# The score products of a graph attention layer, from three split products to one plain fp32 product

## The chip, the cores and the metric

The kernel runs on one core of one Trainium2 chip. The metric is the device time of one launch in microseconds; three runs of the kernel before gave 2661.98, 2662.58 and 2664.06, and their median, 2662.58 us, is the time before. One more execution was taken with the hardware profiler; the trace and every row below are from that one.

The engines are named as in the profile: TensorE (PE, with its weight loads as PEld), VectorE (DVE), ScalarE (ACT), GpSimd (POOL) and SyncE (SP).

## The reference, cut to what matters

Four graph layers run one after the other on 10000 nodes of 512 features, with 5000 edges that go from a node `src` to a node `dst`. The third is the graph attention (GAT) layer, which alone is touched here. For each edge and each of 8 heads of 64 features it needs a score from the two rows at the edge's ends:

```
h = (x @ W.T).reshape(n, 8, 64)
e_src = einsum('ehd,hd->eh', h[src], a_src)
e_dst = einsum('ehd,hd->eh', h[dst], a_dst)
e = leaky_relu(e_src + e_dst, 0.2) * (1 + et_emb[edge_type]) * edge_weight
```

Then come a softmax over the edges that share a receiver, the sum of `h[src]` weighted by it, a residual and a layer norm. `h[src]` is also the value row of the edge. Of the receiving row only the 8 numbers `e_dst` are needed; they are the row of `x` times a 512x8 table, which is `W` contracted with `a_dst`.

## The kernel before, in words

The program is a sequence of phases; each has its own buffers and semaphores and ends with a barrier of all engines. The edges were sorted beforehand into 40 tiles (`ET`) of 128 slots (`P`). `edge_products` handles the tiles of one layer; it is called for two other attention layers (with `attention` true) and for the GAT layer as `gat2` (with `attention` false, names that begin with `gat_` in the trace). What is told here is the GAT call.

Each engine runs its own program, written out by hand in program order, with waits on semaphores between the engines. A tile is a `step`, and the second half of a step (`t.back(1)`) works on the tile before. Four tiles are written out and the rest run as a loop of ten turns of four.

- GpSimd gathers two tiles of 128 rows by index: the sending rows into `xo` and the receiving rows into `xk`, in rings of four buffers. A buffer is free once TensorE has turned its tile. In between GpSimd computes the edge gains (`add_type`).
- TensorE turns both tiles with four 128x128 transposes each into PSUM (`ps_t`, two buffers for each). Then, for the tile before, it makes the values (`W.product`, line 624) and the receiving scores (line 1471).
- ScalarE copies the two turned tiles from PSUM to SBUF as `hi` (line 1409), in the type fp32r; a product of two fp32r blocks is one weight load and one matmul in the trace. VectorE subtracts `hi` from the turned tile and stores the rest as `lo` (line 1370). A product in the source is thus three instructions for each of four blocks (`KC`) of 128 features: hi x hi, hi x lo, lo x hi.
- The values are such a product with 512 columns (12 instructions). ScalarE copies them from PSUM to SBUF (line 1421), VectorE multiplies them by `a_src` (line 1387), reduces each head (line 1389) and adds TensorE's receiving scores (line 1392).
- The receiving scores are such a product of the receiving tile with the dot table, 8 columns (12 instructions, line 1471).

Before the first tile TensorE makes the dot table from plain fp32 operands (lines 1431 and 1432: 16 products in the source), ScalarE copies it as `dhi` (line 1400) and VectorE makes `dlo` (line 1363); TensorE waits for that before the first transposes.

Of the kernel before, what the change touches and what calls it, by code (L numbers as in the profile page):

```python
# [7 lines left out]
F32 = mybir.dt.float32  # L8
F32R = mybir.dt.float32r
BF16 = mybir.dt.bfloat16  # L10
I32 = mybir.dt.int32
ACT = mybir.ActivationFunctionType
ALU = mybir.AluOpType
X = mybir.AxisListType.X

P = 128
N, D, E = 10000, 512, 5000
H, DH, DFF, NTYPE = 8, 64, 64, 8
KC = D // P
# [1224 lines left out]
def edge_products(nc, s, order, name, table, w_other, w_key, values, scores, dots=None, gain=None, shifted=None):  # L1244
# [3 lines left out]
    attention = dots is None  # L1248
    with phase(nc, name) as f:
# [3 lines left out]
        G = 2 if attention else 4  # L1253
        xo, xk = f.sb("xo", [P, G, D]), f.sb("xk", [P, G, D])
        prod = f.sb("prod", [P, 2, D])
        part = {(w, h): f.sb(f"x_{w}_{h}", [P, 2, D], F32R) for w in "ok" for h in ("hi", "lo")}
        ps_t = {(w, b): f.psum(f"t{w}{b}", [P, D]) for w in "ok" for b in range(2)}
        g_other = [f.sem(f"g_other{b}") for b in range(G)]
        g_key = [f.sem(f"g_key{b}") for b in range(G)]
        turned, hi_done, lo_done, v_done, v_read = (f.sem(n) for n in ("turned", "hi_done", "lo_done", "v_done", "v_read"))  # L1260
# [5 lines left out]
        if attention:  # L1266
            q = f.sb("q", [P, 2, D])
            ps_q, ps_k, ps_v = f.psum("q", [P, D]), f.psum("k", [P, D]), f.psum("v", [P, D])
            q_done, k_done, q_read, k_read = (f.sem(n) for n in ("q_done", "k_done", "q_read", "k_read"))
        else:  # L1270
            ps_v, ps_s = f.psum("v", [P, D]), f.psum("s", [P, D])
            w_nat = f.sb("w_nat", [P, KC * D])
            acol, arow = f.sb("acol", [P, KC]), f.sb("arow", [P, D])
            blocks = f.sb("blocks", [P, KC, H])
            part_s = f.sb("part_s", [P, 2, H])
            multiplied, reduced = f.sem("multiplied"), f.sem("reduced")
            emb, pick, term = f.sb("emb", [P, NTYPE * H]), f.sb("pick", [P, ET]), f.sb("term", [P, ET * H])
            emb_loaded, gained = f.sem("emb_loaded"), f.sem("gained")
            dhi, dlo = f.sb("dhi", [P, KC * H], F32R), f.sb("dlo", [P, KC * H], F32R)
            ps_d = f.psum("d", [P, D])  # L1280
            d_loaded, blocks_ready, d_done, d_hi, d_lo = (f.sem(n) for n in ("d_loaded", "blocks_ready", "d_done", "d_hi", "d_lo"))

        @f.block.sync
        def _(sp):
# [70 lines left out]
        @f.block.vector  # L1355
        def _(dve):
            W.split_lo(nc, dve, first)
            if not attention:
                dve.wait_ge(d_loaded, 48)
                nc.vector.tensor_tensor(blocks[:], s.heads, acol[:].unsqueeze(2).to_broadcast([P, KC, H]),  # L1360
                                        ALU.mult).then_inc(blocks_ready, 1)
                dve.wait_ge(d_hi, 1)
                nc.vector.tensor_tensor(dlo[:], ps_d[:, 0:KC * H], dhi[:].bitcast(F32), ALU.subtract).then_inc(d_lo, 1)

            def step(t):
                if t.exists(ET):
                    b = t.slot(2)
                    for j, w in enumerate("ok"):
                        dve.wait_ge(hi_done, 2 * t.m + 1 + j)
                        nc.vector.tensor_tensor(part[w, "lo"][:, b, :], ps_t[w, b][:], part[w, "hi"][:, b, :].bitcast(F32),  # L1370
                                                ALU.subtract).then_inc(lo_done, 1)
                    if t.known() and t.m == 0:
                        W.split_lo(nc, dve, rest)
                t = t.back(1)
                if t.exists(ET):
                    b = t.slot(2)
                    out = scores[:, bass.ts(t.m, H)]
                    if attention:
                        dve.wait_ge(q_read, t.m + 1)
                        dve.wait_ge(k_done, t.m + 1)  # L1380
                        nc.vector.tensor_tensor(prod[:, b, :], ps_k[:], q[:, b, :], ALU.mult).then_inc(k_read, 1)  # L1381
                        dve.wait_ge(k_read, t.m + 1)
                        nc.vector.tensor_reduce(out, prod[:, b, :].rearrange("p (h d) -> p h d", d=DH), X, ALU.add).then_inc(s_read, 1)
                    else:
                        v3 = prod[:, b, :].rearrange("p (h d) -> p h d", d=DH)
                        dve.wait_ge(v_read, t.m + 1)
                        nc.vector.tensor_tensor(prod[:, b, :], values[:, bass.ts(t.m, D)], arow[:], ALU.mult).then_inc(multiplied, 1)
                        dve.wait_ge(multiplied, t.m + 1)
                        nc.vector.tensor_reduce(part_s[:, b, :], v3, X, ALU.add).then_inc(reduced, 1)
                        dve.wait_ge(reduced, t.m + 1)  # L1390
                        dve.wait_ge(s_done, t.m + 1)
                        nc.vector.tensor_tensor(out, ps_s[:, 0:H], part_s[:, b, :], ALU.add).then_inc(s_read, 1)
            tiles(dve, ET, 1, step)

        @f.block.scalar
        def _(act):
            W.split_hi(nc, act, first)
            if not attention:
                act.wait_ge(d_done, 1)
                nc.scalar.activation(dhi[:], ps_d[:, 0:KC * H], ACT.Copy).then_inc(d_hi, 1)  # L1400

            def step(t):
                if t.exists(ET):
                    b = t.slot(2)
                    for j, w in enumerate("ok"):
                        act.wait_ge(turned, 2 * t.m + 1 + j)
                        if t.reuses(2):
                            act.wait_ge(v_done if attention else s_done, t.m - 1)
                        nc.scalar.activation(part[w, "hi"][:, b, :], ps_t[w, b][:], ACT.Copy).then_inc(hi_done, 1)  # L1409
                    if t.known() and t.m == 0:  # L1410
                        W.split_hi(nc, act, rest)
                t = t.back(1)
                if t.exists(ET):
                    b = t.slot(2)
                    if attention:
                        act.wait_ge(q_done, t.m + 1)
                        if t.reuses(2):
                            act.wait_ge(k_read, t.m - 1)
                        nc.scalar.activation(q[:, b, :], ps_q[:], ACT.Copy, scale=DH ** -0.5).then_inc(q_read, 1)
                    act.wait_ge(v_done, t.m + 1)  # L1420
                    nc.scalar.activation(values[:, bass.ts(t.m, D)], ps_v[:], ACT.Copy).then_inc(v_read, 1)  # L1421
            tiles(act, ET, 1, step)

        @f.block.tensor
        def _(pe):
            if not attention:
                pe.wait_ge(d_loaded, 48)
                pe.wait_ge(blocks_ready, 1)
                for m in range(KC):
                    for k in range(KC):  # L1430
                        mm = pe.matmul(ps_d[:, m * H:(m + 1) * H], w_nat[:, k * D + m * P:k * D + (m + 1) * P], blocks[:, k, :],
                                       start=k == 0, stop=k == KC - 1)
                mm.then_inc(d_done, 1)
                pe.wait_ge(d_lo, 1)

            def step(t):
                if t.exists(ET):
                    b = t.slot(2)
                    for w, x, landed in (("o", xo, g_other), ("k", xk, g_key)):
                        pe.wait_ge(landed[t.slot(G)], 16 * t.turn(G) + 16)  # L1440
                        if t.reuses(2):
                            pe.wait_ge(lo_done, 2 * (t.m - 1))
                        transpose_tile(pe, ps_t[w, b], x[:, t.slot(G), :], s.ident).then_inc(turned, 1)
                t = t.back(1)
                if t.exists(ET):
                    b = t.slot(2)
                    hi = {w: part[w, "hi"][:, b, :] for w in "ok"}
                    lo = {w: part[w, "lo"][:, b, :] for w in "ok"}
                    pe.wait_ge(lo_done, 2 * t.m + 2)
                    if attention:  # L1450
                        if t.reuses(1):
                            pe.wait_ge(q_read, t.m)
# [13 lines left out]
                    if not attention:  # L1466
                        if t.reuses(1):
                            pe.wait_ge(s_read, t.m)
                        for k in range(KC):
                            for j, (xp, wp) in enumerate(((hi, dhi), (hi, dlo), (lo, dhi))):  # L1470
                                mm = pe.matmul(ps_s[:, 0:H], xp["k"][:, bass.ts(k, P)], wp[:, bass.ts(k, H)],
                                               start=k == 0 and j == 0, stop=k == KC - 1 and j == 2)
                        mm.then_inc(s_done, 1)
            tiles(pe, ET, 1, step)

# [758 lines left out]
```

## Time and profile before

| | |
|---|---|
| median of three runs | 2662.58 us |
| profiled execution, its own time | 2660.44 us |
| its span | 2658.7 us |
| TensorE busy | 2200.2 us, 83% |
| VectorE busy | 1660.9 us, 62% |
| ScalarE busy | 1190.1 us, 45% |
| GpSimd busy | 1209.5 us, 45% |
| granted TensorE clock, mean | 0.905 |

The span is the time between the first and the last instruction of the profiled execution. Busy shares are over the whole span and mean little for one stage. A granted clock of 1.00 is 2.4 GHz, of 0.50 it is 1.2 GHz. Matmuls and weight loads are pipelined, so their records overlap: the pace is read from start to start. Lines are those of the kernel before.

### The profile page before, as it was taken

What the parts mean: (1) busy time and instruction counts of PE and PEld (TensorE: products, weight loads), DVE (VectorE), ACT (ScalarE), POOL (GpSimd) and SP (SyncE); (2) the same over time, 40 slices, a digit from 0 to 9 for tenths busy, and PEclk for the clock granted to TensorE, in tenths of its full rate; (3) what the DMA queues carried; (4) which work ended last, traced back from release to release, by engine and by line L of the source; (5) the groups of instructions that cost most, each with busy time, mean ns of one, the idle gap of its engine ahead of it and who ended that gap; (6) DMA issues with size and microseconds to landing.
All of it is one profiled execution on the core that took longest, in us unless ns stands there. A gap on an engine that the chain in (4) does not pass through costs nothing. (4 is left out here: it accounts for less than half of the span.)

```text
span 2658.7 us, 41768 instructions
## 1 busy us (share of the span) xinstructions
PE 2200.2 (83%) x10740; PEld 1715.2 (65%) x10740; DVE 1660.9 (62%) x4519; ACT 1190.1 (45%) x2587; POOL 1209.5 (45%) x1030
## 2 busy tenths in 40 slices
PE   4469959996999995996999859967567489999675
PEld 3347748885888884774777658855222178888554
DVE  8768859996223224553899835559699833233297
ACT  3123348996222222333899823324477632222155
POOL 3545327764445550003888645400799622112165
PEclk8689979998999997997999979979899889999855
DMA  2153347785555552115799643323799831211144
GB/s 90 7 175 123 107 151 246 244 246 189 175 177 170 175 183 88 64 59 167 213 267 263 184 141 105 107 69 138 253 362 361 312 118 57 62 55 56 64 164 145
DMA packets 212729, 420.76 MB, mean 158 GB/s; under 512 B 47100, under 2 KB 48860, under 8 KB 211872
## 3 DMA queue, kind: packets, MB, share of 16 engines
q1 hardware_dynamic: 156960, 275.05, 30.5%
q0 software_dynamic: 55680, 144.72, 18.9%
q8 instruction: 31, 0.51, 0.1%
q14 instruction: 58, 0.48, 0.1%
HBM read 284.28 MB, written 148.32 MB: 163 GB/s over the span
## 5 line engine op out<-in xcount | busy, mean ns | idle before, releaser
L642 POOL DMA_INDIRECT qkv_xo<-x_d,other_idx x80 | 76.7, 958 | 442.5 <-PE qkv_ps_tk L631 414.8
L1381 DVE TENSOR_TENSOR qkv_prod<-qkv_ps_k,qkv_q 128x512 f32<-128x512 f32 x80 | 55.3, 692 | 314.4 <-PE qkv_ps_k L624 314.4
L1872 POOL DMA_INDIRECT ffn_x<-edge_out_d,place x80 | 125.8, 1573 | 244.8 <-DMA ffn_x<-x_d 231.2
L1421 ACT ACTIVATE values<-qkv_ps_v 128x512 f32 (+1 forms) x80 | 47.8, 597 | 392.6 <-PE qkv_ps_v L624 392.6
L1059 PE MATMUL agg_ps_r<-agg_v,agg_sel 128*128 128x256 f32 x320 | 130.3, 548 | 71.3 <-DVE agg_a L1203 28.8
L642 POOL DMA_INDIRECT res_g<-edge_out_d,place x80 | 111.1, 1388 | 152.8 <-DMA res_shift<-in_gat_b 137.0
L1370 DVE TENSOR_TENSOR qkv_x_o_lo<-qkv_ps_to,qkv_x_o_hi 128x512 fp32r<-128x512 f32 x80 | 55.3, 691 | 178.2 <-ACT qkv_x_o_hi L1409 178.1
L1609 PE MATMUL res_ps_y<-res_x,packed 128*128 128x512 f32 x160 | 92.1, 659 | 81.1 <-DMA res_g<-edge_out_d,place 52.6
L941 ACT ACTIVATE agg_hi<-agg_ps_t 128x512 fp32r<-128x512 f32 x80 | 47.9, 598 | 226.1 <-PE agg_ps_t L631 226.1
L1666 POOL TENSOR_TENSOR sage_y<-sage_x,sage_half 128x512 f32<-128x512 f32 x80 | 103.7, 1296 | 83.6 <-ACT sage_z L696 66.4
L456 POOL DMA_INDIRECT table_d<-pay,slot x80 | 105.3, 1317 | 62.6 <-issue 62.3
L624 PE MATMUL agg_ps_o<-agg_w_hi,agg_hi 128*128 128x512 f32 x320 | 133.1, 416 | 0.6 <-DVE agg_lo L900 0.6
L624 PE MATMUL qkv_ps_q<-qkv_q_hi,qkv_x_k_hi 128*128 128x512 f32 x320 | 133.0, 415 | 0.0
L1059 PEld LDWEIGHTS agg_ps_r<-agg_v,agg_sel 128*128 128x128 f32 x320 | 75.8, 263 | 87.4 <-issue 29.5
L624 PE MATMUL sage_ps_o<-sage_wr_hi,sage_hi 128*128 128x512 f32 x320 | 132.0, 412 | 0.0
L1866 POOL TENSOR_TENSOR ffn_gained<-ffn_z,ffn_g 128x512 f32<-128x512 f32 x80 | 101.4, 1268 | 55.3 <-ACT ffn_z L1794 55.3
L624 PE MATMUL qkv_ps_q<-qkv_q_hi,qkv_x_k_lo 128*128 128x512 f32 x320 | 125.8, 393 | 0.0
L624 PE MATMUL agg_ps_o<-agg_w_hi,agg_lo 128*128 128x512 f32 x320 | 125.7, 393 | 0.0
L624 PE MATMUL sage_ps_o<-sage_wr_hi,sage_lo 128*128 128x512 f32 x320 | 125.6, 392 | 0.0
L624 PE MATMUL qkv_ps_q<-qkv_q_lo,qkv_x_k_hi 128*128 128x512 f32 x320 | 125.4, 392 | 0.0
L624 PE MATMUL sage_ps_o<-sage_wr_lo,sage_hi 128*128 128x512 f32 x320 | 125.3, 392 | 0.0
L624 PE MATMUL agg_ps_o<-agg_w_lo,agg_hi 128*128 128x512 f32 x320 | 125.3, 392 | 0.0
(355 smaller groups left out, 7296.0 us busy)
## 6 DMA issues: line engine op xcount, KB each, us to landing
edge_out_d<-agg_o SPq DMA_DIRECT2D x80, 256.0 KB, 2.0
sage_x<-in_x SPq DMA_DIRECT2D x80, 256.0 KB, 3.2
x_d<-sage_z SPq DMA_DIRECT2D x80, 256.0 KB, 2.7
qkv_nodes<-x_d SPq DMA_DIRECT2D x80, 256.0 KB, 3.0
xb_d<-qkv_nodes SPq DMA_DIRECT2D x80, 256.0 KB, 2.6
ffn_x<-x_d SPq DMA_DIRECT2D x80, 256.0 KB, 4.5
ffn_xb<-xb_d SPq DMA_DIRECT2D x80, 256.0 KB, 3.6
x_d<-ffn_z SPq DMA_DIRECT2D x80, 256.0 KB, 4.2
```

Source lines behind the costliest of these rows:

```text
L456: self.nc.gpsimd.indirect_dma_start(out=order.table, out_offset=bass.IndirectOffsetOnAxis(ap=order.slot_i[:, t.m:t.m + 1], axis=0), in_=or ...
L624: mm = pe.matmul(out, a[:, bass.ts(k, P)], b[name][:, bass.ts(k, w)], start=k == 0 and j == 0, stop=k == KC - 1 and j == 2)
L642: nc.gpsimd.indirect_dma_start(out=out, out_offset=None, in_=table, in_offset=bass.IndirectOffsetOnAxis(ap=idx[:, t.m:t.m + 1], axis=0)).t ...
L941: nc.scalar.activation(hi[:, b, :], ps_t[b][:], ACT.Copy).then_inc(hi_done, 1)
L1059: pe.matmul(self.sum_half(t, h), self.sel[:, r, :], self.v[:, r, self.half(h)], start=True, stop=True).then_inc(self.summed[h], 1)
L1370: nc.vector.tensor_tensor(part[w, "lo"][:, b, :], ps_t[w, b][:], part[w, "hi"][:, b, :].bitcast(F32), ALU.subtract).then_inc(lo_done, 1)
L1381: nc.vector.tensor_tensor(prod[:, b, :], ps_k[:], q[:, b, :], ALU.mult).then_inc(k_read, 1)
L1421: nc.scalar.activation(values[:, bass.ts(t.m, D)], ps_v[:], ACT.Copy).then_inc(v_read, 1)
L1609: mm = pe.matmul(out, s.ident, t, start=j == 0, stop=j == len(tiles_in) - 1)
L1666: nc.gpsimd.tensor_tensor(y[:, t9.slot(4), :], x[:, t9.slot(16), :], half[:, t9.slot(2), :], ALU.add).then_inc(y_done, 1)
L1866: nc.gpsimd.tensor_tensor(gained[:, b, :], z2[:, b, :], g2[:], ALU.mult).then_inc(gain_done, 1)
L1872: nc.gpsimd.indirect_dma_start(out=x[:, r, :], out_offset=None, in_=s.edge_out, in_offset=bass.IndirectOffsetOnAxis(ap=order.place[:, t.m: ...
```

## The change

In the GAT call the receiving rows are no longer split. ScalarE copies the turned receiving tile as plain fp32 into a new buffer `key_t` (two buffers), VectorE makes no `lo` of it, and the dot table stays whole as `dots_w`. TensorE makes one plain fp32 product for each of four blocks where there were three fp32r ones. The values are made as before. `LO` is the number of `lo` tiles per step: 2 for the attention layers, as before, and 1 for GAT. As `lo` no longer tells TensorE that the receiving tile was read, it waits for ScalarE's copies (`hi_done`) where it reuses PSUM and before the score products.

```diff
+        halves = [("o", "hi"), ("o", "lo")] + ([("k", "hi"), ("k", "lo")] if attention else [])
+        LO = len(halves) // 2
+        part = {(w, h): f.sb(f"x_{w}_{h}", [P, 2, D], F32R) for w, h in halves}
...
-            dhi, dlo = f.sb("dhi", [P, KC * H], F32R), f.sb("dlo", [P, KC * H], F32R)
+            dots_w, key_t = f.sb("dots_w", [P, KC * H]), f.sb("key_t", [P, 2, D])
...
# VectorE, setup and step
-                dve.wait_ge(d_hi, 1)
-                nc.vector.tensor_tensor(dlo[:], ps_d[:, 0:KC * H], dhi[:].bitcast(F32), ALU.subtract).then_inc(d_lo, 1)
...
-                    for j, w in enumerate("ok"):
+                    for j, w in enumerate("ok"[0:LO]):
...
# ScalarE, setup and step
-                nc.scalar.activation(dhi[:], ps_d[:, 0:KC * H], ACT.Copy).then_inc(d_hi, 1)
+                nc.scalar.activation(dots_w[:], ps_d[:, 0:KC * H], ACT.Copy).then_inc(d_copied, 1)
...
-                        nc.scalar.activation(part[w, "hi"][:, b, :], ps_t[w, b][:], ACT.Copy).then_inc(hi_done, 1)
+                        whole = part[w, "hi"] if attention or w == "o" else key_t
+                        nc.scalar.activation(whole[:, b, :], ps_t[w, b][:], ACT.Copy).then_inc(hi_done, 1)
...
# TensorE, setup and step
-                pe.wait_ge(d_lo, 1)
+                pe.wait_ge(d_copied, 1)
...
-                            pe.wait_ge(lo_done, 2 * (t.m - 1))
+                            pe.wait_ge(lo_done, LO * (t.m - 1))
+                            if not attention:
+                                pe.wait_ge(hi_done, 2 * (t.m - 1))
...
-                    pe.wait_ge(lo_done, 2 * t.m + 2)
+                    pe.wait_ge(lo_done, LO * t.m + LO)
...
+                        pe.wait_ge(hi_done, 2 * t.m + 2)
                         for k in range(KC):
-                            for j, (xp, wp) in enumerate(((hi, dhi), (hi, dlo), (lo, dhi))):
-                                mm = pe.matmul(ps_s[:, 0:H], xp["k"][:, bass.ts(k, P)], wp[:, bass.ts(k, H)],
-                                               start=k == 0 and j == 0, stop=k == KC - 1 and j == 2)
+                            mm = pe.matmul(ps_s[:, 0:H], key_t[:, b, bass.ts(k, P)], dots_w[:, bass.ts(k, H)],
+                                           start=k == 0, stop=k == KC - 1)
                         mm.then_inc(s_done, 1)
```

## Rows read from the trace of the kernel before

**Rows 1.** The page, span and busy time: us (share of the span) x instructions.

```profile
span 2658.7 us, 41768 instructions
PE 2200.2 (83%) x10740; PEld 1715.2 (65%) x10740; DVE 1660.9 (62%) x4519; ACT 1190.1 (45%) x2587; POOL 1209.5 (45%) x1030
```

**Rows 2.** Busy time by stretches: stretch, its length, engines, clock, DMA share, GB/s.

```profile
26.00:27.00 1.00, 0.38 (x2) 0.30 (x2) 0.49 (x3) 0.00 (x0) 0.00 (x0) 1.00 0.00 0
1555.00:1562.00 7.00, 6.83 (x32) 6.74 (x32) 0.00 (x0) 0.13 (x1) 2.04 (x4) 0.50 0.00 0
1562.00:1567.00 5.00, 4.65 (x19) 4.36 (x20) 2.58 (x5) 2.45 (x5) 1.61 (x2) 0.50 0.05 9
1567.00:1570.00 3.00, 3.00 (x16) 2.48 (x16) 0.38 (x1) 0.38 (x1) 2.30 (x3) 0.91 0.69 198
1570.00:1761.00 191.00, 191.00 (x1235) 171.59 (x1235) 108.35 (x193) 64.23 (x115) 82.27 (x90) 1.00 0.33 96
```

**Rows 3.** Groups, 1569 to 1763: busy us, mean ns | idle before, releaser.

```profile
L624 PE MATMUL gat_ps_v<-gat_v_lo,gat_x_o_hi 128*128 128x512 f32 x157 | 61.5, 391 | 0.0
...
L642 POOL DMA_INDIRECT gat_xo<-x_d,other_idx x34 | 32.9, 966 | 73.1 <-PE gat_ps_tk L631 68.8 <-POOL gain L1333 4.1 <-issue 0.2
...
L1387 DVE TENSOR_TENSOR gat_prod<-values,gat_arow 128x512 f32<-128x512 f32 x40 | 27.8, 695 | 76.7 <-ACT values L1421 76.7
...
L1421 ACT ACTIVATE values<-gat_ps_v 128x512 f32 (+1 forms) x40 | 23.9, 597 | 88.9 <-PE gat_ps_v L624 88.9
```

**Rows 4.** Timeline of two tiles, ScalarE's evictions of the values: start us, us.

```profile
1653.70 0.60 ACT L1421 ACTIVATE values<-gat_ps_v 128x512 f32 x1 [2.19 <-PE gat_ps_v L624]
...
1658.64 0.60 ACT L1421 ACTIVATE values<-gat_ps_v 128x512 f32 x1 [2.19 <-PE gat_ps_v L624]
```

**Rows 5.** Timeline of one tile on TensorE: start us, us.

```profile
1653.18 0.39 PE L624 MATMUL gat_ps_v<-gat_v_hi,gat_x_o_lo 128*128 128x512 f32 x1
1653.41 0.17 PE L1471 MATMUL gat_ps_s<-gat_dhi,gat_x_k_hi 128*128 128x8 f32 x1
1653.44 0.25 PE L1471 MATMUL gat_ps_s<-gat_dlo,gat_x_k_hi 128*128 128x8 f32 x1
...
1654.55 0.25 PE L1471 MATMUL gat_ps_s<-gat_dhi,gat_x_k_lo 128*128 128x8 f32 x1
1654.66 0.66 PE L631 MATMUL gat_ps_to<-packed,gat_xo 128*128 128x128 f32 x4
1655.16 0.60 PE L631 MATMUL gat_ps_tk<-packed,gat_xk 128*128 128x128 f32 x4
1655.51 0.48 PE L624 MATMUL gat_ps_v<-gat_v_hi,gat_x_o_hi 128*128 128x512 f32 x1
```

**Rows 6.** Line 1431, the dot table: ns min/median/max, first and last start us.

```profile
L1431 PEld LDWEIGHTS gat_ps_d<-gat_blocks,gat_w_nat x32: 288/333/333, 1554.8 to 1561.4; 128*128 128x128 f32 x32
```

**Rows 7.** Line 399, a plain fp32 product in an earlier stage.

```profile
L399 PEld LDWEIGHTS rank_ps_accd<-rank_scand,packed x2: 186/188/189, 26.2 to 26.3; 128*128 128x128 f32 x2
```

**Rows 8.** Line 1609, plain fp32 products of 512 columns in a later stage.

```profile
L1609 PE MATMUL res_ps_y<-res_g,packed x160: 592/592/1061, 1882.0 to 2106.6; 128*128 128x512 f32 x160
```

**Rows 9.** Line 1471, the score products; the third of its three kinds.

```profile
L1471 PE MATMUL gat_ps_s<-gat_dhi,gat_x_k_lo x160: 252/253/253, 1569.6 to 1762.4; 128*128 128x8 f32 x160
```

**Rows 10.** Timeline of the stage's end.

```profile
1761.45 0.60 ACT L1421 ACTIVATE values<-gat_ps_v 128x512 f32<-128x512 f32 x1 [3.42 <-PE gat_ps_v L624]
...
1763.53 0.17 DVE L1392 TENSOR_TENSOR scores<-gat_ps_s,gat_part_s 128x8 f32<-128x8 f32 x1
```

**Rows 11.** Timeline of the setup, VectorE and then TensorE.

```profile
1562.10 0.19 DVE L1363 TENSOR_TENSOR gat_dlo<-gat_ps_d,gat_dhi 128x32 fp32r<-128x32 f32 x1 [7.38 <-ACT gat_dhi L1400]
...
1562.35 1.11 PE L631 MATMUL gat_ps_to<-packed,gat_xo 128*128 128x128 f32 x4 [0.51 <-DVE gat_dlo L1363]
1563.25 1.06 PE L631 MATMUL gat_ps_tk<-packed,gat_xk 128*128 128x128 f32 x4
```

**Rows 12.** Line 1064, register operations in TensorE's queue in the next stage.

```profile
L1064 PEldq FUSED_REGOPS  x68: 46/46/51, 1795.6 to 2639.4; - x68
```

More of the change, by code:

```diff
@@ L1255, in edge_products @@
         prod = f.sb("prod", [P, 2, D])
-        part = {(w, h): f.sb(f"x_{w}_{h}", [P, 2, D], F32R) for w in "ok" for h in ("hi", "lo")}
+        halves = [("o", "hi"), ("o", "lo")] + ([("k", "hi"), ("k", "lo")] if attention else [])
+        LO = len(halves) // 2
+        part = {(w, h): f.sb(f"x_{w}_{h}", [P, 2, D], F32R) for w, h in halves}
         ps_t = {(w, b): f.psum(f"t{w}{b}", [P, D]) for w in "ok" for b in range(2)}
@@ L1278, in edge_products @@
             emb_loaded, gained = f.sem("emb_loaded"), f.sem("gained")
-            dhi, dlo = f.sb("dhi", [P, KC * H], F32R), f.sb("dlo", [P, KC * H], F32R)
+            dots_w, key_t = f.sb("dots_w", [P, KC * H]), f.sb("key_t", [P, 2, D])
             ps_d = f.psum("d", [P, D])
-            d_loaded, blocks_ready, d_done, d_hi, d_lo = (f.sem(n) for n in ("d_loaded", "blocks_ready", "d_done", "d_hi", "d_lo"))
+            d_loaded, blocks_ready, d_done, d_copied = (f.sem(n) for n in ("d_loaded", "blocks_ready", "d_done", "d_copied"))
         @f.block.sync
@@ L1446, in step @@
                     b = t.slot(2)
-                    hi = {w: part[w, "hi"][:, b, :] for w in "ok"}
-                    lo = {w: part[w, "lo"][:, b, :] for w in "ok"}
-                    pe.wait_ge(lo_done, 2 * t.m + 2)
+                    hi = {w: part[w, "hi"][:, b, :] for w in "ok"[0:LO]}
+                    lo = {w: part[w, "lo"][:, b, :] for w in "ok"[0:LO]}
+                    pe.wait_ge(lo_done, LO * t.m + LO)
                     if attention:
```

## The prediction

> **What bounds the kernel now.** I read the page first: TensorE is busy for 83% of a span of 2658.7 us [rows 1]. That is an average over stages that follow each other with a barrier between them, so the worth of this change is read in its one stage, the edge products of the GAT layer, from about 1562 to 1764 us. The busy time by stretches comes next [rows 2]: over the 191 us from 1570 to 1761 TensorE is busy for all 191.00, at a granted clock of 1.00 (2.4 GHz), while VectorE has 108, ScalarE 64 and GpSimd 82. The groups of instructions say the same from the other side [rows 3]: TensorE's groups show no idle time before them, while ScalarE's eviction of the values waited 88.9 us for TensorE's products, VectorE's multiplication waited 76.7 us behind that eviction, and GpSimd's gathers waited 68.8 us for TensorE to turn a tile and so free a buffer. Everybody waits for TensorE; it sets the pace, one tile in 1658.64 - 1653.70 = 4.94 us [rows 4].
>
> One tile in TensorE's order of time [rows 5]: the last of the twelve 512-column products of the values starts at 1653.18, the twelve small score products run from 1653.41 until the next transposes start at 1654.66, and the next tile's first value product starts at 1655.51. So the score products hold TensorE for 1.25 us of the 4.94. The first follows under the cover of the long product before it; from the second (1653.44) to the twelfth (1654.55) there are ten steps of 0.111 us, and the transposes start 0.11 after the twelfth. The records last 0.25 us, but they overlap; what counts is the 0.111 from start to start.
>
> **The products: twelve become how many?** A plain fp32 product is not one instruction. The stage's setup already holds this very form, the dot table: 128x128 fp32 weights, 8 columns, plain fp32, lines 1431 and 1432, two nested loops of four, so 16 products in the source. The trace has 32 weight loads and 32 matmuls of them [rows 6]: two pairs for a product. Four plain products are therefore eight pairs in place of twelve, not four.
>
> What does a pair cost? The 32 start between 1554.8 and 1561.4, so (1561.4 - 1554.8)/31 = 0.213 us each, but at a granted clock of 0.50, 1.2 GHz [rows 2, 6]. At 1.00 the trace has one plain product with its two pairs, line 399: two weight loads of 187 ns mean in 0.30 us together [rows 2, 7], so the second starts 0.30 - 0.187 = 0.113 after the first, with a hundredth of rounding. Half of 0.213 is 0.107. Both stand beside the fp32r pairs' 0.111, and I take 0.111. As ends I keep 0.10, half of the slow row less a hundredth for rounding, and 0.213, the slow row as it stands.
>
> So a tile loses 12 - 8 = 4 steps: 4 x 0.111 = 0.444 us, and its period becomes 4.50.
>
> The Trainium skill, "FP8 and Floating Point Precision", TensorE Precision Notes, has a rule that speaks against the change: true fp32 takes four passes through the array, for the four combinations of high and low parts. Read as four weight loads, the change would make 16 pairs of 12. The rows disagree on the weight loads: two for a product [rows 6]. They agree on streaming: a plain 512-column instruction lasts 592 ns [rows 8], an fp32r one 391 [rows 3], 0.2 us more, about as much as a second run of 512 columns at 2.4 GHz. At 8 columns that second run would be 8/512 x 0.2 = 0.003 us an instruction, 0.025 a tile, 1 us in all if nothing hid it; by the rows of line 399 it does not show.
>
> **How many tiles count.** The 160 matmuls of each of the three kinds are four for each of 40 tiles [rows 9]. Those of the last tile have no successor on TensorE: its values are evicted from 1761.45, and VectorE's multiplication, reduction and addition end the stage at 1763.53 + 0.17 [rows 10], while TensorE's last score product starts at 1762.4 [rows 9]. That tail hangs on the value products and keeps its length. So 39 x 0.444 = 17.3 us.
>
> **The setup.** The dot table was split in two: ScalarE's copy, VectorE's subtraction at 1562.10, and after it the first transposes at 1562.35 [rows 11]. With the subtraction gone TensorE starts about 1562.35 - 1562.10 = 0.25 us earlier. The first value products no longer wait for VectorE's second subtraction; I put that at 0 to 0.1. Together 0.3.
>
> **What goes at nothing.** VectorE loses one 512-column subtraction a tile, ScalarE's copy of the turned receiving rows only changes its target: both engines wait for TensorE already [rows 3], so neither gains nor costs anything. No DMA and nothing on SP's or GpSimd's queue is added or moved.
>
> **What is late next.** With a period of 4.50 TensorE's nearest condition is the eviction of the values, which must be over before the next value products. It ends at 1653.70 + 0.60 = 1654.30 [rows 4], and they start at 1655.51 [rows 5]: 1.21 us to spare, 0.77 after the change. GpSimd waited 68.8 us over 34 gathers, 2 us a tile [rows 3], of which 0.44 is used up. VectorE needs 108/191 x 4.94 = 2.8 us a tile now and 0.7 less after. So the whole 0.444 comes through.
>
> **The added waits.** Per tile TensorE gets three more: each of the two transposes also waits for ScalarE's copies of two tiles before, and the score products wait for the copy of their own tile. All three were met one period earlier or more (the copy follows the transposes by under 2 us, and the products come a period later), so they stall nothing; queued behind them are only the transposes, the score products and through them the gathers. What remains is their handling in TensorE's queue. The nearest row is a register operation there, 46 ns [rows 12]. If it were exposed each time: 3 x 0.046 x 40 = 5.5 us. In the tile's order [rows 5] the transposes with two waits start 0.11 after the last score product, no later than a score product without any; I take 0 and keep 5.5 as the end.
>
> **The sum.** 17.3 + 0.3 = 17.6 us off. Against the profiled execution's own time of 2660.44 us (span 2658.7 and 1.7 around it) that is 2642.8; it lies 2.1 us under the median of the runs, 2662.58, so as a median I predict 2645.0 us, -0.66%.
>
> **The rivals.**
>
> *A plain pair keeps the slow price.* If the 0.213 us [rows 6] were not the clock's doing but that form's own, eight pairs would take 8 x 0.213 = 1.70 us in place of 12 x 0.111 = 1.33: 0.37 a tile longer, 39 x 0.37 = 14.5, less 0.3: 2677 us, slower. It decides from 12 x 0.111/8 = 0.167 us a pair upward. For it: in the whole stage no plain 8-column product ran at 2.4 GHz. Against it: line 399 at the full clock [rows 7], and the transposes, four of which take 1563.25 - 1562.35 = 0.90 us at 0.50 [rows 11] and 1655.16 - 1654.66 = 0.50 at 1.00 [rows 5]. A product of four weight loads ends on the same side: 16 x 0.111 = 1.78, +0.444 a tile, 17.3 longer less 0.3: 2679.6 us; the two loads a product in the setup [rows 6] speak against it. That is the four passes of the Trainium skill (the section named above), read as loads. Chance of both together 0.04.
>
> *The waits' handling shows.* All three are exposed: 17.6 - 5.5 = 12.1 off, 2650.5 us. For it: the small products give the queue little cover. Against it: the 0.11 us at the transposes. Chance 0.08.
>
> *Another engine takes over.* Something paces the stage at 4.94 of itself, and TensorE, though busy in every record, only fills the time: then only the setup's 0.3 is left, 2662.3 us. Against it speak all three waits [rows 3]. Chance 0.04.
>
> **How the numbers follow.** The forecast has 0.84. Its own width: the time at which the clock rises in this stage (between 1567 and 1570, after 5 us of transposes and first products at 0.50 [rows 2]) may move by a few us when the work before it is 0.25 earlier and less dense, which at half speed is 1 to 2 us; a hundredth on the pair's step, which is its low end of 0.10 too, is 8 x 39 x 0.01 = 3 us; the runs before spread by 2 us. That gives 2641 to 2650. To hold eight in ten with part of the second rival the range is 2641 to 2651. A measurement of this kernel can tell about 0.2% (5.3 us) from no change; forecast and exposed waits are both faster by more than that: 0.92; the third rival is the same: 0.04; the first is slower: 0.04.
>
> **What would show it.** In the changed trace: 320 weight loads and 320 matmuls of the score products (eight a tile; 640 would be four passes), at full clock 0.11 us from start to start; a period of the values' eviction of 4.50 us; TensorE still without idle time in the stage, and the gathers' wait for the transposes shorter by about 0.4 us a tile; the interval between the last score product and the transposes still 0.11 (0.15 or more would be the waits); the stage about 17.6 us shorter and no other stage changed. A period of 4.94 with idle time on TensorE, or steps near 0.2 us, would make the prediction wrong.

## The result and the profile after

The changed kernel took 2644.26 us, median of four runs (2641.73 to 2647.38), against 2662.98 for the kernel before in the same series (2661.98 to 2664.06). That is 18.7 us or 0.70% faster by the medians; the ratio estimated from all the runs is 0.9935, with a 95% interval of 0.9922 to 0.9949. The forecast was 2645.0.

The page of the changed kernel, span and busy time; its own time was 2644.45 us:

```profile
span 2642.6 us, 41437 instructions
PE 2182.6 (83%) x10580; PEld 1698.2 (64%) x10580; DVE 1636.9 (62%) x4478; ACT 1192.5 (45%) x2587; POOL 1209.5 (46%) x1030
```

TensorE has 160 matmuls fewer than before [rows 1], 4 for each of 40 tiles, and VectorE 41 instructions fewer (40 subtractions of the receiving tiles and one of the table). The score products are now line 1474 and the dot table line 1432. Both by line, as ns min/median/max, first and last start:

```profile
L1474 PEld LDWEIGHTS gat_ps_s<-gat_dots_w,gat_key_t x320: 187/192/192, 1571.0 to 1745.7; 128*128 128x128 f32 x160
L1474 PE MATMUL gat_ps_s<-gat_dots_w,gat_key_t x320: 170/256/256, 1571.2 to 1745.7; 128*128 128x8 f32 x160
...
L1432 PEld LDWEIGHTS gat_ps_d<-gat_blocks,gat_w_nat x32: 288/333/333, 1558.0 to 1564.6; 128*128 128x128 f32 x32
```

There are 320 pairs: the 160 products of the source, two pairs each, as the dot table showed [rows 6]. One tile of the changed kernel on TensorE, as start us and us, where the eight small products stand in one line:

```profile
1647.24 0.95 PE L1474 MATMUL gat_ps_s<-gat_dots_w,gat_key_t 128*128 128x8 f32 x8
1648.05 0.63 PE L631 MATMUL gat_ps_to<-packed,gat_xo 128*128 128x128 f32 x4
1648.52 0.60 PE L631 MATMUL gat_ps_tk<-packed,gat_xk 128*128 128x128 f32 x4
1648.88 0.48 PE L624 MATMUL gat_ps_v<-gat_v_hi,gat_x_o_hi 128*128 128x512 f32 x1
...
1651.71 0.95 PE L1474 MATMUL gat_ps_s<-gat_dots_w,gat_key_t 128*128 128x8 f32 x8
```

Read it against [rows 5]. From the first score product to the transposes it was 1.25 us and is 1648.05 - 1647.24 = 0.81, the price of eight pairs at 0.111 with the first under cover. The rest of the tile is as before: 0.83 from the transposes to the first value product (0.85 before) and 2.83 to the next score products. The period is 1651.71 - 1647.24 = 4.47 us. ScalarE's evictions of the values have the same period; they answer [rows 4]:

```profile
1647.53 0.60 ACT L1422 ACTIVATE values<-gat_ps_v 128x512 f32 x1 [2.19 <-PE gat_ps_v L624]
...
1652.00 0.60 ACT L1422 ACTIVATE values<-gat_ps_v 128x512 f32 x1 [2.19 <-PE gat_ps_v L624]
```

The waits of the stage in the changed kernel, as who waited for whom: us in total, times, longest:

```profile
ACT values L1422 <- PE gat_ps_v L624: 84.6, 39, 2.2
DVE gat_prod L1387 <- ACT values L1422: 79.7, 39, 2.5
POOL gat_xo L642 <- PE gat_ps_tk L631: 61.6, 28, 7.6
```

All still end at TensorE. GpSimd's sum holds one wait of 7.6 us at the stage's start, which [rows 3] leave out; without it 27 waits make 54.0/27 = 2.0 us a time, where 27 were 68.8/27 = 2.5 before. The 14.8 us between the sums are about 0.4 us for each of the 34 gathers of [rows 3], as the forecast had it.

The setup and the end of the stage in the changed kernel, as timeline, for [rows 10, 11]:

```profile
1565.08 0.20 ACT L1400 ACTIVATE gat_dots_w<-gat_ps_d 128x32 f32<-128x32 f32 x1 [14.79 <-PE gat_ps_d L1432]
1565.33 1.11 PE L631 MATMUL gat_ps_to<-packed,gat_xo 128*128 128x128 f32 x4 [0.29 <-ACT gat_dots_w L1400]
...
1747.33 0.17 DVE L1392 TENSOR_TENSOR scores<-gat_ps_s,gat_part_s 128x8 f32<-128x8 f32 x1
```

TensorE now waits for ScalarE's copy alone. With these starts the whole span divides as follows. The third column is a second profiled execution of the same changed kernel, told of below:

| part of the span, us | before | changed | changed again |
|---|---|---|---|
| start to the dot table's first pair | 1554.8 | 1558.0 | 1554.8 |
| from there to the first transposes | 7.5 | 7.3 | 7.3 |
| first transposes to the last score | 201.2 | 182.0 | 183.6 |
| last score to the end | 895.2 | 895.3 | 897.5 |

The stage alone gives 19.2 and 17.6 us. The first row and the last, where no instruction of the change lies, move by 2 to 3 us between executions; one profiled execution against another can therefore not tell the gain closer than that, but the stage can.

Within the stage the plainest measure is the 39 intervals from the first eviction of the values to the last, which took 18.0 us less in both profiles of the changed kernel. 38 of them are 0.47 us shorter each. The last is shorter by 0.23 alone, 3.78 us where it was 4.01 (1761.45 in [rows 10] less 1757.44): no transposes stand there any more, and in the changed kernel the last tile's value products start at 1742.21, 0.14 after the eviction that frees their buffer ends (1741.47 + 0.60).

### The profile page after: what moved, and what is told of

It reads as the page before. It is cut to its first block and busy times, and to the rows that moved or that the text cites. A ratio compares the mean times of both kernels' runs of the same rounds, so it can differ in the third digit from the quotient of the medians.

```text
span 2642.6 us, 41437 instructions
## 1 busy us (share of the span) xinstructions
PE 2182.6 (83%) x10580; PEld 1698.2 (64%) x10580; DVE 1636.9 (62%) x4478; ACT 1192.5 (45%) x2587; POOL 1209.5 (46%) x1030
## 5 line engine op out<-in xcount | busy, mean ns | idle before, releaser
L732 ACT ACTIVATE res_z<-res_y,res_n_rs 128x512 f32<-128x512 f32 x160 | 121.0, 802 | 10.7 <-DMA x_d<-res_z 9.8
```

The lines of the kernel that those rows point to most:

```text
L732: return self.nc.scalar.activation(out, x, ACT.Identity, bias=self.rs[:, r, 2 + again:3 + again], scale=self.rs[:, r, again:again + 1])
```

## The experiments

The theory: TensorE paces the stage, and what a score product costs there is its number of pairs times 0.111 us, whatever the type. The rivals: the gain comes from VectorE's freed time or from plain fp32 as such; the waits cost something; another engine is near to setting the pace. Each kernel below has one time and one profile unless more runs are told; beside the first four the kernel before took 2660.97 us, beside the next four 2658.31. The period is read between the same instruction of two neighbouring tiles.

**The waits alone.**

```diff
                             pe.wait_ge(lo_done, 2 * (t.m - 1))
+                            if not attention:
+                                pe.wait_ge(hi_done, 2 * (t.m - 1))
...
+                        pe.wait_ge(hi_done, 2 * t.m + 2)
                         for k in range(KC):
```

> The kernel before with the change's three extra waits a tile on TensorE, twelve score products as before. If the waits are hidden, as I take them to be: period of a tile 4.94 us, from the first transposes to the last score 201 us, the time within 1 us of the kernel before. If their handling shows (46 ns each): period 5.08 and 5.5 us more.

TensorE's timeline with the waits alone:

```profile
1654.11 0.17 PE L1474 MATMUL gat_ps_s<-gat_dhi,gat_x_k_hi 128*128 128x8 f32 x1
...
1655.37 0.66 PE L631 MATMUL gat_ps_to<-packed,gat_xo 128*128 128x128 f32 x4
...
1659.05 0.17 PE L1474 MATMUL gat_ps_s<-gat_dhi,gat_x_k_hi 128*128 128x8 f32 x1
```

Period 4.94, stage 201.1 us, time 2661.17. The interval to the transposes is 1.26, a hundredth more than in [rows 5], which is within the rounding of the rows. The waits are hidden.

**The score products twice.**

```diff
+                        for k in range(KC):
+                            mm = pe.matmul(ps_s[:, H:2 * H], key_t[:, b, bass.ts(k, P)], dots_w[:, bass.ts(k, H)],
+                                           start=k == 0, stop=k == KC - 1)
                         mm.then_inc(s_done, 1)
```

> The changed kernel with the four plain score products made twice, the second time into eight columns of PSUM that nobody reads: 16 pairs of weight load and matmul a tile in place of eight. If TensorE is the bound and a pair costs 0.111 us: period 4.47 + 8 x 0.111 = 5.36 us, 39 x 0.89 = 34.6 us over the changed kernel, 2679 us. If another engine paced the stage, up to 0.5 us a tile would vanish in it: 2660 us or less. If a pair's price were lower and the gain came from elsewhere, less than 20 us.

Its timeline; line 1477 is the second eight:

```profile
1651.35 0.95 PE L1474 MATMUL gat_ps_s<-gat_dots_w,gat_key_t 128*128 128x8 f32 x8
1652.16 1.04 PE L1477 MATMUL gat_ps_s<-gat_dots_w,gat_key_t 128*128 128x8 f32 x8
1653.05 0.64 PE L631 MATMUL gat_ps_to<-packed,gat_xo 128*128 128x128 f32 x4
...
1656.72 0.95 PE L1474 MATMUL gat_ps_s<-gat_dots_w,gat_key_t 128*128 128x8 f32 x8
```

The second eight take 1653.05 - 1652.16 = 0.89 us, 0.111 a pair, and the period is 5.37. Time 2679.13, as the theory had it. A plain pair with 8 columns costs 0.111 us at the full clock, and all of it counts.

**More columns in each product**, 128 and 256 in place of 8:

```diff
-                            mm = pe.matmul(ps_s[:, 0:H], key_t[:, b, bass.ts(k, P)], dots_w[:, bass.ts(k, H)],
+                            mm = pe.matmul(ps_s[:, 0:128], key_t[:, b, bass.ts(k, P)],
+                                           dots_w[:, bass.ts(k, H)].unsqueeze(1).to_broadcast([P, 128 // H, H]),
                                            start=k == 0, stop=k == KC - 1)
```

> The changed kernel with 128 columns in each plain score product in place of 8 (the table's eight repeated sixteen times; only eight are read). Theory: a pair costs the weight load, 0.111 us, as long as its columns run in less; two runs of 128 columns at 2.4 GHz are 0.107. So period 4.47 to 4.5 and the time of the changed kernel within 2 us. Rival, the columns are paid on top of the load: 8 x 2 x 120 / 2.4 GHz = 0.8 us a tile more, 31 us.

> The changed kernel with 256 columns in each plain score product in place of 8. Theory that each of the two instructions of a plain product runs its columns twice: 0.213 us a pair in place of 0.111, 8 x 0.10 = 0.82 us a tile, period 5.29, about 32 us over the changed kernel. Rival, each runs them once: 0.107 us, no change against 8 columns.

TensorE with 128 columns, then with 256:

```profile
1655.06 1.05 PE L1474 MATMUL gat_ps_s<-gat_dots_w,gat_key_t 128*128 128x128 f32 x8
1655.95 0.60 PE L631 MATMUL gat_ps_to<-packed,gat_xo 128*128 128x128 f32 x4
```

```profile
1657.74 1.89 PE L1474 MATMUL gat_ps_s<-gat_dots_w,gat_key_t 128*128 128x256 f32 x8
1659.47 0.60 PE L631 MATMUL gat_ps_to<-packed,gat_xo 128*128 128x128 f32 x4
```

Eight pairs take 0.89 us with 128 columns (0.111 each; only the first has lost its cover) and 1.73 with 256 (0.216 each, or 512/2.4 GHz = 0.213). The periods are 4.50 and 5.36, the times 2648.70 and 2680.34. The first time is 4.4 us over the changed kernel's, where 2 at most was expected; its stage took 184.5 us, only 0.9 more than the changed kernel's in the second profile, and most of the rest lies ahead of the stage, whose first transposes start at 1566.7. So from 8 to 128 columns a pair's price does not depend on its columns, which leaves the weight load as the likely price; at 256 the columns set it, and each instruction of a plain product takes the time of two runs of them. This agrees with the four passes that the Trainium skill states ("FP8 and Floating Point Precision", TensorE Precision Notes): two loads, and on each the time of two runs of the columns.

**Eight fp32r pairs.** The rows stay split; the halves of the table stand side by side.

```diff
-                            for j, (xp, wp) in enumerate(((hi, dhi), (hi, dlo), (lo, dhi))):
-                                mm = pe.matmul(ps_s[:, 0:H], xp["k"][:, bass.ts(k, P)], wp[:, bass.ts(k, H)], ...
+                            pe.matmul(ps_s[:, 0:2 * H], hi["k"][:, bass.ts(k, P)], dcat[:, k, :], ...
+                            mm = pe.matmul(ps_s[:, 0:H], lo["k"][:, bass.ts(k, P)], dcat[:, k, 0:H], ...
```

> The kernel before (receiving rows split in hi and lo, fp32r, VectorE's subtraction kept), with the two halves of the dot table side by side: one pair gives hi x dhi and hi x dlo in 16 columns, a second adds lo x dhi, and VectorE adds the two groups of eight columns with one more small addition. Eight fp32r pairs a tile in place of twelve. Theory that the number of pairs is all: period about 4.5 us, stage 182 to 184 us, the time of the changed kernel within 3 us. Rival that plain fp32 or VectorE's freed time is what gives the gain: period 4.94, stage 201, the time of before.

```profile
1653.12 0.17 PE L1474 MATMUL gat_ps_s<-gat_dcat,gat_x_k_hi 128*128 128x16 f32 x1
1653.15 0.25 PE L1476 MATMUL gat_ps_s<-gat_dcat,gat_x_k_lo 128*128 128x8 f32 x1
1653.26 0.26 PE L1474 MATMUL gat_ps_s<-gat_dcat,gat_x_k_hi 128*128 128x16 f32 x1
...
1653.93 0.66 PE L631 MATMUL gat_ps_to<-packed,gat_xo 128*128 128x128 f32 x4
...
1657.62 0.17 PE L1474 MATMUL gat_ps_s<-gat_dcat,gat_x_k_hi 128*128 128x16 f32 x1
```

0.81 us from the first to the transposes and a period of 4.50; time 2641.96. With all of VectorE's work kept and no plain product in the loop the gain is the same but for 0.02 us a tile (16.4 us against the kernel before beside it, one run of each): it is the number of pairs.

**One product of four.** Three of the four feature blocks are left out.

```diff
-                        for k in range(KC):
+                        for k in range(1):
```

> The changed kernel with only the first of the four score products of a tile (one block of 128 features of four; the other three are left out): two pairs in place of eight. Theory that TensorE still paces the stage: 0.67 us a tile less, period 3.80, stage 156 us, 2618 us. Rival that the next bound is near (the eviction of the values, which must end before the next value products, or GpSimd's gathers): period stays above 4.0, 2626 us or more.

TensorE, then ScalarE in the same stretch:

```profile
1652.36 0.28 PE L1474 MATMUL gat_ps_s<-gat_dots_w,gat_key_t 128*128 128x8 f32 x2
...
1653.39 0.47 PE L624 MATMUL gat_ps_v<-gat_v_hi,gat_x_o_hi 128*128 128x512 f32 x1
...
1656.24 0.28 PE L1474 MATMUL gat_ps_s<-gat_dots_w,gat_key_t 128*128 128x8 f32 x2
```

```profile
1652.65 0.60 ACT L1422 ACTIVATE values<-gat_ps_v 128x512 f32 x1 [2.27 <-PE gat_ps_v L624]
```

The period is 1656.24 - 1652.36 = 3.88 where 3.80 was expected, and the time 2621.54, between the two expectations. The eviction ends at 1653.25 and the value products start 0.14 later. In [rows 4] it ends at 1654.30, and VectorE's multiplication, which waits for it alone, starts at 1654.43, also 0.13 later. The 0.14 is also what the last interval of the changed kernel showed. So here the eviction of the values releases TensorE: the next limit lies at about 3.9 us, and the rival that it is near was partly right for this kernel; at 4.47 there are still 0.6 us to spare.

**VectorE's subtraction kept.**

```diff
+                        dve.wait_ge(hi_done, 2 * t.m + 2)
+                        nc.vector.tensor_tensor(lo_k[:, b, :], ps_t["k", b][:], key_t[:, b, :], ALU.subtract).then_inc(lo_k_done, 1)
```

> The changed kernel with VectorE still making lo of the turned receiving tile, into a buffer that nobody reads, and the turned tile's PSUM buffer freed only after it. If VectorE's freed time is worth nothing, as I take it to be: period 4.47 to 4.48, stage 182 us, the changed kernel's time within 2 us. If it is worth something, up to 0.68 us a tile or 27 us more.

Its period is 4.47, its stage 183.3 us, its time 2643.24. VectorE's freed 0.68 us a tile are worth nothing here.

**The values in plain fp32 too.**

```diff
-                    W.product(pe, ps_v[:], hi["o"], lo["o"], "v").then_inc(v_done, 1)
+                        for k in range(KC):
+                            mm = pe.matmul(ps_v[:], other_t[:, b, bass.ts(k, P)], v_w[:, bass.ts(k, D)], start=k == 0, stop=k == KC - 1)
+                        mm.then_inc(v_done, 1)
```

> The changed kernel with the value products in plain fp32 as well, from unsplit rows and weights: eight pairs of 512 columns in place of twelve fp32r pairs; VectorE subtracts nothing in the tile loop. Theory that a plain instruction runs its columns twice: 2 x 512 / 2.4 GHz = 0.427 us a pair, 3.41 us a tile in place of 2.83, period about 5.05, 23 us over the changed kernel, 2667 us. Rival that fewer pairs are always cheaper (0.2275 us a pair as in fp32r): 1.8 us in place of 2.83, period 3.5, 40 us faster.

```profile
1652.53 3.60 PE L1479 MATMUL gat_ps_v<-gat_v_w,gat_other_t 128*128 128x512 f32 x8
1655.97 0.95 PE L1485 MATMUL gat_ps_s<-gat_dots_w,gat_key_t 128*128 128x8 f32 x8
1656.78 0.63 PE L631 MATMUL gat_ps_to<-packed,gat_xo 128*128 128x128 f32 x4
...
1657.69 2.74 PE L1479 MATMUL gat_ps_v<-gat_v_w,gat_other_t 128*128 128x512 f32 x6
```

The values take 3.44 us where they took 2.83, 0.43 a pair, and the period is 5.16, 0.11 over the expectation: 0.03 of it in the value products, 0.08 between the transposes and the first of them (0.91 for 0.83). There the first weight load starts 0.33 after the second transposes, as in the changed kernel, but its matmul starts 0.11 after the load (1657.58 to 1657.69) where it was 0.03 (1648.85 to 1648.88); why stays open. Time 2673.88, slower than the kernel before beside it. At 512 columns eight plain pairs lose to twelve fp32r pairs; the same exchange that pays for 8 columns costs here.

**The operands exchanged.** If a pair costs the larger of its load and its columns, the 128-column load is the place to save.

```diff
-                            pe.matmul(ps_s[:, 0:2 * H], hi["k"][:, bass.ts(k, P)], dcat[:, k, :], ...
-                            mm = pe.matmul(ps_s[:, 0:H], lo["k"][:, bass.ts(k, P)], dcat[:, k, 0:H], ...
+                            pe.matmul(ps_s[0:2 * H, 0:P], dcat[:, k, :], hi["k"][:, bass.ts(k, P)], ...
+                            mm = pe.matmul(ps_s[0:2 * H, 0:P], dcat[:, k, :], lo["k"][:, bass.ts(k, P)], ...
...
+                        nc.scalar.activation(flat[0:2 * H, b, :], ps_s[0:2 * H, 0:P], ACT.Copy).then_inc(flat_done, 1)
...
+                    pe.transpose(ps_e[:, 0:P], flat[:, t2.slot(2), :], s.ident).then_inc(e_done, 1)
```

> The split rows of the kernel before, but with the operands of the score products exchanged: the two halves of the dot table (16 columns) are the stationary operand, the turned receiving rows the moving one with 128 columns, hi and then lo, eight fp32r pairs a tile. The scores come out as 16 rows of 128; ScalarE copies them, TensorE turns them with one transpose, VectorE adds the two halves. Theory that a pair costs the larger of its weight load and its columns, and that a load of 16 columns is short: 128 columns at 2.4 GHz are 0.053 us, with some overhead 0.06 a pair, 0.5 a tile with the first, 0.11 for the transpose: period about 4.3 us, 2636 to 2639 us, 5 to 8 us under the changed kernel. Rival that a weight load costs the same whatever its columns: 0.81 + 0.11 a tile, period 4.6, 2648 us. Rival that the longer way of the scores over ScalarE and back stalls TensorE: period 4.5 or more with idle time on TensorE.

TensorE's timeline, and the loads of line 1488 as ns min/median/max:

```profile
1654.09 0.22 PE L1488 MATMUL gat_ps_s<-gat_x_k_hi,gat_dcat 128*16 128x128 f32 x1
1654.14 0.22 PE L1489 MATMUL gat_ps_s<-gat_x_k_lo,gat_dcat 128*16 128x128 f32 x1
...
1654.56 0.60 PE L631 MATMUL gat_ps_to<-packed,gat_xo 128*128 128x128 f32 x4
1655.00 0.60 PE L631 MATMUL gat_ps_tk<-packed,gat_xk 128*128 128x128 f32 x4
1655.43 0.27 PE L1462 MATMUL gat_ps_e<-packed,gat_flat 128*128 128x128 f32 x1
1655.46 0.48 PE L624 MATMUL gat_ps_v<-gat_v_hi,gat_x_o_hi 128*128 128x512 f32 x1
...
1658.29 0.22 PE L1488 MATMUL gat_ps_s<-gat_x_k_hi,gat_dcat 128*16 128x128 f32 x1
...
L1488 PEld LDWEIGHTS gat_ps_s<-gat_x_k_hi,gat_dcat x160: 93/94/96, 1569.6 to 1734.1; 128*16 128x16 f32 x160
```

The eight pairs take 0.47 us, 0.059 each, the transpose of the scores adds 0.07 to the tile, and the period is 4.20, under the 4.3 that was expected. In four runs the median was 2636.23 us, against 2663.08 for the kernel before beside it; the ratio is 0.9904, interval 0.9889 to 0.9919. This kernel beats both. It shows for fp32r pairs that the load was the price: with 128 columns to load a step is 0.111 us and a load's record 192 ns, with 16 they are 0.059 us and 94 ns, and what is left is about the 128 moving columns, 128/2.4 GHz = 0.053 us. That a load's time goes with its columns is also what the Trainium skill states ("TensorE: Matmul & The Clock Gate", LDWEIGHTS). For plain pairs the same cause is argued from their equal price and was not shown by a shorter load.

**The changed kernel again**, beside that one.

> The changed kernel itself, beside the kernel before and the exchanged operands on one chip: 17 to 20 us under the kernel before, period 4.48, stage 182 to 184 us; how far the stage varies by the time at which the clock rises in it is read from its trace.

2645.41 us, median of five runs (2643.88 to 2647.22), ratio 0.9938, interval 0.9925 to 0.9952; period 4.47, stage 183.6. The exchanged operands are 9.2 us under it. Its stage and that of the first profile differ by 1.6 us at one period. The busy time by stretches shows why, first of the changed kernel's first profile, then of this one (stretch, length, PE, PEld, DVE, ACT, POOL, granted clock, DMA share, GB/s):

```profile
1565.00:1568.00 3.00, 2.71 (x14) 2.67 (x14) 0.69 (x1) 1.39 (x3) 0.00 (x0) 0.50 0.00 0
1568.00:1571.00 3.00, 3.00 (x17) 2.55 (x16) 0.69 (x1) 1.09 (x2) 2.32 (x3) 0.99 0.32 85
```

```profile
1562.00:1567.00 5.00, 4.91 (x20) 4.62 (x21) 1.38 (x2) 2.43 (x5) 1.86 (x2) 0.50 0.08 14
1567.00:1570.00 3.00, 3.00 (x16) 2.46 (x14) 0.00 (x0) 0.28 (x1) 2.05 (x3) 0.81 0.70 183
```

With the first transposes at 1565.3 the clock was up to 0.99 from 1568, so they and the first products ran at the lower level for some 2.8 us. With the transposes at 1562.1 it was at 0.50 until 1567 and at 0.81 on average to 1570, which puts its rise at about 1568.1 and the work at the lower level at 6.0 us. Half of the 3.2 us between them is 1.6, the difference of the stages.

## Why the prediction was right

By its steps, each with what the runs showed:

- *TensorE sets the pace.* Shown by the doubled products, where every added pair came through, and by the single product, where the pace followed down to 3.88 us.
- *Four plain products are eight pairs, not four and not sixteen.* The trace has 320 pairs for 160 products.
- *A pair costs 0.111 us.* 0.111 in the changed kernel and in the doubled one. The slow-price rival, which would have made the kernel slower, needed 0.167 or more and is out; the 0.213 of the dot table was the clock's doing.
- *0.444 us a tile.* This term was a little small. The period went from 4.94 to 4.47, 0.47 us. Score products to transposes was met (1.25 - 0.81 = 0.44); the rest are a few hundredths among the transposes, 0.47 from the first four to the second where it was 0.50. It is not the type alone: behind eight fp32r pairs of 8 and 16 columns that step stays at 0.49, but behind products of 128 moving columns it is 0.43 to 0.44 with either type. The cause stays open.
- *The whole of it comes through, 39 times.* This missed in the last interval, where no transposes cover the eviction of the values: 0.23 us came through there. The 39 together gave 18.0 us in place of 17.3. For all other tiles the eviction is over early enough, as forecast; the spare time is 0.6 us and not 0.77, as the products start 0.14 after the eviction.
- *The tail keeps its length, and the setup gives 0.3.* The tail did: from the last eviction to the last score it is 2.08 us in both. The setup gave 0.2, and from the transposes to the first value products another 0.05 in the second profile, where both lie at the lower clock as before.
- *The added waits cost nothing.* Shown by the kernel with the waits alone.
- *VectorE's relief is worth nothing.* Shown twice, by the subtraction kept and by eight fp32r pairs.
- *The clock's rise may move the stage by 1 to 2 us.* It moved by 1.6 between two executions of one kernel. In the kernel before the clock rose at about 1567.5 (0.91 on average from 1567 to 1570 [rows 2]), 5.2 us after the first transposes. The 2.8 us of the first profile add 1.2 us to the 18.0 of the tiles, and the 6.0 of the second take 0.4 back: with the 0.05 above that is the 19.2 and 17.6 of the table.
- *No other stage changes.* Their code is the same, but their times moved by 2 to 3 us between executions, and over all the profiles the dot table's first pair starts anywhere from 1552.8 (eight fp32r pairs) to 1559.4 us (128 columns). The 17.6 us of the forecast came out at 18.7 in the medians and at 17.7 in the later series. Of the 1.1 above the forecast the tiles explain 0.7, and the rest is within this scatter; that the median came within 0.7 us of the forecast is closer than the scatter warrants, and so in part luck.

## What to carry to other kernels

A product of few columns was paid here by its pairs of weight load and matmul: count the pairs that the trace shows for one product of the source, not the products, and price them by the step from start to start at the clock of that stage. One plain fp32 product (two pairs) beat three split ones at 8 moving columns and lost at 512. At 128 it should still win, by an estimate: its two pairs cost 2 x 0.111 us, and three fp32r pairs with the same load no less than at 8 columns, 3 x 0.111. So the same exchange has to be worked out for each product anew. Where the load is the bound and the output is narrow, try the operands exchanged, so that the narrow one is loaded.

## What had not been expected

Neither of the following was in the prediction; the experiments' expectations had the first, and the second in part. Plain fp32 with 128 moving columns costs 0.111 us a pair, as much as with 8: sixteen times the output for 0.03 us a tile of period. And the exchanged operands, though their scores go through ScalarE, a transpose and one more addition, take 0.27 us off a tile's period of 4.47: 0.34 saved on the pairs, of which TensorE paid back only 0.07 for the transpose, where 0.11 had been expected.
